# Recommender kernel: pair product and outer-weight sum read one input from PSUM, row numbers made up front, 512 gathers written out without the gate

### What is the reference?

```python
emb = tables[jnp.arange(F)[None, :], sparse]
Lz = jnp.einsum('bfe,dfe->bd', emb, Wz) + bz
inner = jnp.einsum('bie,bje->bij', emb, emb)
Lp_inner = jnp.einsum('bij,dij->bd', inner, Wpi) + bpi
s = emb.sum(axis=1)
outer = s[:, :, None] * s[:, None, :]
Lp_outer = jnp.einsum('bij,dij->bd', outer, Wpo) + bpo
L1 = Lz + Lp_inner + Lp_outer + B1
deep_x = jnp.concatenate([L1, dense], axis=1)
h = jnp.tanh(deep_x @ W1 + b1)
h = jnp.tanh(h @ W2 + b2)
out = (h @ W3 + b3)[:, 0]
```

### What does the change do?

- Pair product: a new TensorE matmul with a 64x128 pattern of two identity matrices (`stack2`) writes the sums, doubled over the partitions, to PSUM (`ps_s`). The multiplication reads that and `s_rot` from SBUF. The sums are kept once (`s_now`, two copies instead of four) and stored to DRAM twice.
- Outer-weight sum: in eight pieces during tile 0. ScalarE copies a piece of `wpo_mirror` to `ps_s`, VectorE adds it to `wpo_sb`.
- Row numbers: all 512 columns in `rows_all`, the first tile's first; no `row_no`, no copies, no gate. The gathers are written out, without a loop, and from tile 2 on each quarter waits for the transposes of the same quarter two tiles earlier.
- `ps_t` has one buffer instead of two. The load of `base_sb` moves to ScalarE's DMA queue.

```diff
         def _(pool):
-            def gather_next(t, parity):
-                pool.wait_ge(row_no_ready, t + 1)
-                nc.gpsimd.tensor_tensor(pool_gate_out[:], pool_gate_in[:], pool_gate_in[:],
-                                        ALU.add).then_inc(gate_cleared, 1)
-                gather(parity)
-            with pool.Fori(0, NT // 2 - 1) as u:
-                gather_next(u * 2 + 2, 0)
-                gather_next(u * 2 + 3, 1)
+            for t in range(NT):
+                for j in range(NQ):
+                    if t == 0 and j == 0:
+                        pool.wait_ge(first_rows_ready, 1)
+                    if t == 1 and j == 0:
+                        pool.wait_ge(all_rows_ready, 1)
+                    if t >= 2:
+                        pool.wait_ge(transposed, quarter(t - 2, j))
+                    for c in range(j * CQ, (j + 1) * CQ):
+                        n = t * CALLS + c
+                        nc.gpsimd.indirect_dma_start(
+                            out=emb[:, t % 2, c, :], out_offset=None, in_=rows,
+                            in_offset=bass.IndirectOffsetOnAxis(ap=rows_all[:, n:n + 1], axis=0),
+                        ).then_inc(gathered[t % 2][j], DMA_INC)
...
             def transposes(t, parity, use, j):
-                if not (isinstance(t, int) and t == 0 and j < 2):
-                    pe.wait_ge(embT_ready, quarter(t, j - 2))
+                if not (isinstance(t, int) and t == 0 and j == 0):
+                    pe.wait_ge(embT_ready, quarter(t, j - 1))
...
+            def double_sums(t):
+                pe.wait_ge(s_ready, t + 1)
+                nc.tensor.matmul(ps_s[:, 0:TB], stack_sb[:], s_now[:],
+                                 start=True, stop=True).then_inc(s_doubled, 1)
...
                 before = 1 - parity
+                double_sums(t - 1)
                 contract_linear(t - 1, before, 0, LIN1)
...
             def form_pairs(t):
                 dve.wait_ge(rot_loaded, (t * 2 + 2) * DMA_INC)
-                nc.vector.tensor_tensor(pairs[:, 0:NR - 1, :], s_rot[:, 0:NR - 1, :],
-                                        s_twice[:].unsqueeze(1).to_broadcast([P, NR - 1, TB]), ALU.mult)
-                nc.vector.tensor_tensor(pairs[0:E, NR - 1, :], s_rot[0:E, NR - 1, :], s_twice[0:E, :],
+                dve.wait_ge(s_doubled, t + 1)
+                nc.vector.tensor_tensor(pairs[:, 0:NR - 1, :],
+                                        ps_s[:, 0:TB].unsqueeze(1).to_broadcast([P, NR - 1, TB]),
+                                        s_rot[:, 0:NR - 1, :], ALU.mult)
+                nc.vector.tensor_tensor(pairs[0:E, NR - 1, :], ps_s[0:E, 0:TB], s_rot[0:E, NR - 1, :],
                                         ALU.mult).then_inc(pairs_ready, 1)
...
+            def add_mirror(g):
+                dve.wait_ge(mirror_staged, g + 1)
+                staged = ps_s[:].rearrange("p (c d) -> p c d", c=2)
+                if g == 0:
+                    nc.vector.tensor_tensor(wpo_sb[0:E, 1, :], staged[0:E, 1, :], wpo_sb[0:E, 1, :], ALU.add)
+                    last = nc.vector.tensor_tensor(wpo_sb[E:P, 0:2, :], staged[E:P], wpo_sb[E:P, 0:2, :], ALU.add)
+                else:
+                    last = nc.vector.tensor_tensor(wpo_sb[:, 2 * g:2 * g + 2, :], staged,
+                                                   wpo_sb[:, 2 * g:2 * g + 2, :], ALU.add)
+                last.then_inc(mirror_added, 1)
...
-            nc.vector.tensor_tensor(wpo_sb[0:E, 1:NR - 1, :], wpo_sb[0:E, 1:NR - 1, :],
-                                    wpo_mirror[0:E, 1:NR - 1, :], ALU.add).then_inc(wpo_summed, 1)
-            nc.vector.tensor_tensor(wpo_sb[E:P, 0:NR - 1, :], wpo_sb[E:P, 0:NR - 1, :],
-                                    wpo_mirror[E:P, 0:NR - 1, :], ALU.add).then_inc(wpo_summed, 1)
+                if j == 1:
+                    dve.wait_ge(wpo_loaded, 2 * DMA_INC)
+                    for g in range(NR // 4):
+                        add_mirror(g)
+                if j == 2:
+                    for g in range(NR // 4, NR // 2):
+                        add_mirror(g)
...
+            def stage_mirror(g):
+                if g > 0:
+                    act.wait_ge(mirror_added, g)
+                nc.scalar.copy(ps_s[:], wpo_mirror[:, 2 * g:2 * g + 2, :].rearrange("p c d -> p (c d)")
+                               ).then_inc(mirror_staged, 1)
```

More of the change, by code:

```diff
@@ L32, in build_rec @@
 def build_rec(nc, sparse_t, dense_t, tables, wz_t, wpi_t, wpo_a, wpo_b, w1, w2, w3,
-              bias_cols, b3, ident, field_base, out):
+              bias_cols, b3, ident, stack2, field_base, out):
     F, V, E = tables.shape
@@ L80, in build_rec @@
         tanh_warm = sb("tanh_warm", [P, 1])
+        stack_sb = sb("stack_sb", [E, P])
         raw = sb("raw", [P, NT * CALLS], I32)
@@ L85, in build_rec @@
         rows_all = sb("rows_all", [P, NT * CALLS], I32)
-        row_no = sb("row_no", [P, 2, CALLS], I32)
-        pool_gate_in = sb("pool_gate_in", [P, 1], I32)
-        pool_gate_out = sb("pool_gate_out", [P, 1], I32)
         emb = sb("emb", [P, 2, CALLS, E])
@@ L94, in build_rec @@
         s_half = sb("s_half", [P, NQ, SQ])
-        s_twice = sb("s_twice", [P, TB])
+        s_now = sb("s_now", [E, TB])
         s_rot = sb("s_rot", [P, NR, TB])
@@ L101, in build_rec @@
         s_dram = nc.dram_tensor("s_scratch", [P, TB], F32, kind="Internal").ap()
-        ps_t = pb("ps_t", [P, 2, PQ * P])
+        ps_t = pb("ps_t", [P, PQ * P])
+        ps_s = pb("ps_s", [P, PQ * P])
         ps_g = pb("ps_g", [P, 2, CQ, P])
@@ L120, in build_rec @@
         bias_step = sem("bias_step")
-        wpo_summed = sem("wpo_summed")
-        row_no_ready = sem("row_no_ready")
-        gate_cleared = sem("gate_cleared")
+        first_rows_ready = sem("first_rows_ready")
+        all_rows_ready = sem("all_rows_ready")
+        mirror_staged = sem("mirror_staged")
+        mirror_added = sem("mirror_added")
         gathered = [[sem(f"gathered{b}{j}") for j in range(NQ)] for b in range(2)]
@@ L132, in build_rec @@
         s_ready = sem("s_ready")
+        s_doubled = sem("s_doubled")
         s_stored = sem("s_stored")
@@ L155, in _ @@
             sp.dma_start(raw[:, 0:CALLS], sparse_t[:, 0:CALLS]).then_inc(raw_loaded, DMA_INC)
-            sp.dma_start(base_sb[:], field_base).then_inc(base_loaded, DMA_INC)
             sp.dma_start(raw[:, CALLS:], sparse_t[:, CALLS:]).then_inc(raw_rest_loaded, DMA_INC)
             sp.dma_start(id_sb[:], ident).then_inc(id_loaded, DMA_INC)
+            sp.dma_start(stack_sb[:], stack2).then_inc(id_loaded, DMA_INC)
             sp.dma_start(bias_sb[:], bias_cols).then_inc(bias_loaded, DMA_INC)
@@ L173, in _ @@
                 sp.wait_ge(s_ready, t + 1)
-                sp.dma_start(s_dram, s_twice[:]).then_inc(s_stored, DMA_INC)
-                sp.wait_ge(s_stored, (t + 1) * DMA_INC)
+                for h in range(2):
+                    sp.dma_start(s_dram[h * E:(h + 1) * E, :], s_now[:]).then_inc(s_stored, DMA_INC)
+                sp.wait_ge(s_stored, (t + 1) * (2 * DMA_INC))
                 for h in range(2):
@@ L216, in transposes @@
                 pe.wait_ge(gathered[parity][j], use * (CQ * DMA_INC))
-                if not (isinstance(t, int) and t == 0 and j < 2):
-                    pe.wait_ge(embT_ready, quarter(t, j - 2))
+                if not (isinstance(t, int) and t == 0 and j == 0):
+                    pe.wait_ge(embT_ready, quarter(t, j - 1))
                 for k in range(PQ):
                     c = j * CQ + 2 * k
-                    mm = nc.tensor.transpose(ps_t[:, j % 2, k * P:(k + 1) * P],
+                    mm = nc.tensor.transpose(ps_t[:, k * P:(k + 1) * P],
                                              emb[:, parity, c:c + 2, :].rearrange("p c e -> p (c e)"), id_sb[:])
@@ L313, in step @@
                 layer3(t - 1)
-            pe.wait_ge(id_loaded, DMA_INC)
+            pe.wait_ge(id_loaded, 2 * DMA_INC)
             for j in range(NQ):
@@ L320, in _ @@
             pe.wait_ge(wpi_loaded, DMA_INC)
-            pe.wait_ge(wpo_summed, 2)
+            pe.wait_ge(mirror_added, NR // 2)
             pe.wait_ge(mlp_loaded, 6 * DMA_INC)
@@ L327, in _ @@
             t, parity = NT - 1, 1
+            double_sums(t)
             contract_linear(t, parity, 0, LIN)
@@ L346, in _, with number_rows @@
         def _(dve):
-            def bound_rows(lo, hi, done):
+            def number_rows(lo, hi):
                 nc.vector.tensor_scalar(bounded[:, lo:hi], raw[:, lo:hi], float(-V), float(V - 1),
                                         ALU.max, ALU.min).then_inc(rows_step, 1)
-                dve.wait_ge(rows_step, done + 1)
-                nc.vector.tensor_scalar(from_end[:, lo:hi], bounded[:, lo:hi], 0.0, float(V),
+                nc.vector.tensor_scalar(from_end[:, lo:hi], raw[:, lo:hi], 0.0, float(V),
                                         ALU.is_lt, ALU.mult).then_inc(rows_step, 1)
-                dve.wait_ge(rows_step, done + 2)
```

(50 more changed lines are left out.)

### What does the profiler show before the change?

One profiled execution on the slowest core, in us unless ns is written; L12 is line 12 of the kernel. 1 busy time (PEld: TensorE's weight loads), 2 busy tenths in 40 slices (PEclk: granted clock), 3 DMA queues, 4 the chain that ended last, 5 costly groups with the idle time before them and its releaser, 6 DMA issues.

```text
span 707.2 us, 11244 instructions
## 1 busy us (share of the span) xinstructions
PE 542.5 (77%) x4192; PEld 495.0 (70%) x4192; DVE 299.5 (42%) x794; ACT 322.9 (46%) x834; POOL 515.3 (73%) x531
## 2 busy tenths in 40 slices
PE   0335978787877877887887886977889688877887
PEld 0225868687776867777686875867778687877886
DVE  1355535433433543444454433544435254534340
ACT  0450645525444553545545444553536356444440
POOL 5778777777777777777777777777777777777700
PEclk9999979789899988979799898998879798998998
DMA  8614141141514114141321414123151412314130
GB/s 312 212 32 78 25 85 33 31 85 27 89 26 87 28 30 85 26 91 23 63 52 30 84 27 92 24 56 59 26 89 26 91 22 55 62 26 89 28 72 0
DMA packets 55058, 43.83 MB, mean 62 GB/s; under 512 B 9699, under 2 KB 46323, under 8 KB 54515
## 3 DMA queue, kind: packets, MB, share of 16 engines
q1 hardware_dynamic: 38660, 26.84, 17.8%
q0 software_dynamic: 16384, 16.81, 11.5%
HBM read 42.56 MB, written 1.06 MB: 62 GB/s over the span
## 4 chain that ended last, share of the span: by engine, by line
POOL 73%; issue 22%; PE 3%; DMA 1%; ACT 1%; POOLq 0%; DVE 0%; SPq 0%; DVEq 0%
POOL emb L189 72%; PE ps_l L263 1%; PE ps_l L245 1%; PE ps_l L254 1%; POOL pool_gate_out L198 0%; ACT linT L472 0%; DMA emb<-tables,row_no 0%; DMA base_sb<-field_base 0%; PE ps_mlp L275 0%; PE ps_mlp L282 0%; POOLq L53 0%; PE ps_mlp L288 0%; POOLq L208 0%; PE ps_mlp L272 0%; PE ps_t L222 0%
## 5 line engine op out<-in xcount | busy, mean ns | idle before, releaser
L189 POOL DMA_INDIRECT emb<-tables,row_no x512 | 512.2, 1000 | 157.2 <-issue 153.6
L472 ACT COPY linT<-embT 64x256 f32<-64x256 f32 x256 | 162.9, 636 | 302.4 <-DVE embT L390 300.1
L390 DVE COPY embT<-ps_t 128x512 f32<-128x512 f32 x64 | 44.3, 692 | 292.8 <-PE ps_t L222 292.8
L245 PE MATMUL ps_l<-linT,wz_sb 128*128 128x128 f32 x1024 | 158.6, 328 | 11.5 <-DVE wpo_sb L446 11.4
L245 PEld LDWEIGHTS ps_l<-linT,wz_sb 128*128 128x128 f32 x1024 | 153.8, 242 | 17.5 <-issue 17.5
L342 ACT COPY gram<-ps_g 32x64 f32<-32x64 f32 x512 | 136.9, 267 | 54.0 <-PE ps_g L234 47.8
L342 DVE COPY gram<-ps_g 32x64 f32<-32x64 f32 x512 | 135.8, 265 | 41.1 <-PE ps_g L234 35.0
L222 PE MATMUL ps_t<-id_sb,emb 128*128 128x128 f32 x256 | 49.8, 326 | 127.6 <-DMA emb<-tables,row_no 127.6
L263 PE MATMUL ps_l<-pairs,wpo_sb 128*128 128x128 f32 (+1 forms) x1088 | 145.8, 292 | 0.0
L263 PEld LDWEIGHTS ps_l<-pairs,wpo_sb 128*128 128x128 f32 (+1 forms) x1088 | 136.1, 202 | 7.6
L222 PEld LDWEIGHTS ps_t<-id_sb,emb 128*128 128x128 f32 x256 | 32.8, 162 | 137.1 <-DMA emb<-tables,row_no 79.8
(11 more groups left out here) (27 smaller groups left out, 103.0 us busy)
## 6 DMA issues: line engine op xcount, KB each, us to landing
s_rot<-s_scratch SPq DMA_DIRECT2D x16, 544.0 KB, 5.8
emb<-tables,row_no POOLq DMA_INDIRECT x512, 2.4
s_rot<-s_scratch SPq DMA_DIRECT2D x16, 512.0 KB, 8.0
wpo_sb<-wpo_a SPq DMA_DIRECT2D x1, 2176.0 KB, 16.6
wpo_mirror<-wpo_b SPq DMA_DIRECT2D x1, 2176.0 KB, 21.9
wz_sb<-wz_t SPq DMA_DIRECT2D x1, 2048.0 KB, 8.8
wpi_sb<-wpi_t SPq DMA_DIRECT2D x1, 1024.0 KB, 11.2
s_scratch<-s_twice SPq DMA_DIRECT2D x16, 64.0 KB
```

The source lines that it names most:

```text
L189: nc.gpsimd.indirect_dma_start(out=emb[:, parity, c, :], out_offset=None, in_=rows, in_offset=bass.IndirectOffsetOnAxis(ap=row_no[:, parit ...
L245: nc.tensor.matmul(ps_l1[:, d, :], wz_sb[:, f, d * P:(d + 1) * P], linT[:, parity, f, :], start=(i == 0), stop=False)
L390: nc.vector.tensor_copy(embT[:, j, :], ps_t[:, j % 2, :]).then_inc(embT_ready, 1)
L472: last = nc.scalar.copy(linT[g * E:(g + 1) * E, parity, :, c0:c0 + SQ], src)
```

### How fast was the old version?

| | |
|---|---|
| time, median of 3 runs | 710.61 us (710.36 to 713.89) |
| span of the profiled execution | 707.2 us |
| mean granted TensorE clock | 0.879 of full speed |
| TensorE busy | 542.5 us (77%) |
| GpSimd busy | 515.3 us (73%) |
| ScalarE busy | 322.9 us (46%) |
| VectorE busy | 299.5 us (42%) |
| DMA, mean | 62 GB/s |

### What was expected?

The prediction took GpSimd's 512 back-to-back gathers to set the end. From 710.6 us it took 28 us of stretching and 2 us of gates, giving 680.6 us; predicted 680.5 us, range 677 to 687.

### Faster or slower?

New time over old: 0.958, so faster.

The changed kernel takes 680.78 us (median of 4 runs, 679.91 to 681.50) against 711.12 us (4 runs, 710.36 to 713.89): a ratio of 0.958, 95% interval 0.955 to 0.960. The span went from 707.2 to 678.9 us; the profiled execution after took 680.72 us by its own time, 1.8 us more than its span.

What follows compares the result with a forecast made beforehand.

Steps and rivals of the forecast that it cites:

- The exclusive port: GpSimd's gathers beside VectorE operations: two SBUF inputs give VectorE exclusive use of an SBUF port, holding a gather until the operation ends.
- the step: Pair products and outer-weight sums on VectorE: with one input in PSUM, the exclusive use of the SBUF port should go.
- Stretching: GpSimd's 512 gathers beside VectorE operations: 28 us to go, 6 us at outer-weight sums and 22 us at 15 pair products.
- The gates: Between GpSimd's gathers: each gate makes gather to gather 1.41 us instead of 1.25, so 14 x 0.16 = 2 us go.
- instruction loading: GpSimd's written-out gathers: strongest way to the other side, 0.06 us more for each of 512 gathers, 31 us back, 712 us.
- The staging in tile 0: TensorE in tile 0: delayed by a few us, which the wait in later tiles takes up.
- The work after the last gather: Transposes, contractions and the small network at the end: 33 us (673.9 to 707.2) that stay.
- the new matmul: TensorE's added matmul for the doubled sums: hides behind the sums' way through DRAM; no size given.

### Why was the prediction right?

**The main cause.** The change made the kernel 30 us faster (711.12 to 680.78 us) because gathers no longer wait for VectorE. GpSimd's 512 gathers stand back to back on the path to the end, and each of the 17 large VectorE operations with both inputs in SBUF (two outer-weight sums, 15 pair products) held one gather up until the operation ended; with one input in PSUM none does. The mean gather went from 1000 to 945 ns, 28.6 us in all; the traced span shrank by 28.3 us. With the pair product alone put back to two SBUF inputs, and its length unchanged at 2.29 us, the kernel took 703.7 us, 22.9 us more than the changed one; with the outer-weight sum alone put back it took 686.7 us, 6.0 us more. The two make 28.9 of the 30.3 us; these medians come from two comparisons, in which the kernel before took 711.12 and 710.16 us.

**The exclusive port.** The prediction took the gathers to end when the VectorE operations do, and read from this that such an operation has an SBUF port to itself. The hold is borne out: 17 of 17 held gathers of the kernel before end 0.81 to 0.83 us after the operation's end (not at it), wherever in it they began. The shortest wait at a pair product was 0.9 us, the longest 2.0 us; this too shows a hold, not a slower pace. The runs show the hold and that it needs the second input in SBUF; that a port is what is held they don't show. That the step also works for an operation with two inputs, one of them in PSUM, was the part no row of before showed; the trace after does, with 945 ns for the mean of 512 gathers beside the same 2282 ns of pair product. The Trainium skill (SBUF — State Buffer, section "Who interferes with whom") says that a VectorE instruction with two SBUF inputs contends with a GpSimd instruction that reads SBUF, and one with at most one SBUF input outside the 2-port modes doesn't; the runs with large operations agree.

**The sizes.** Stretching was put at 28 us, with 6 us for the outer-weight sums and 22 us for the pair products. The traces differ by 28.6 us; within the trace of before 6.0 us lie at the outer-weight sums and 22.4 us at the pair products, and the kernels with one of them put back took 6.0 and 22.9 us more than the changed one. The gates were put at 2 us (14 x 0.16, from one gate); the gaps between gathers shrank by 1.5 us, as half of the gates cost only about 0.07 us. With the gathers alone changed and both sums left as they were, the kernel took 708.96 us, not distinguishable from 710.16 us (the interval allows at most 2.4 us less), so the loop, gate and copies explain at most a small part. The first gather starts 0.5 us earlier, which was not in the sum.

**The written-out gathers.** The feared cost of instruction loading, 0.06 us for each gather and 31 us in all, a figure that no row of before gave, didn't come: 0.30 us of issue before a gather, as before.

**Tile 0.** The staging in tile 0 was to delay TensorE there by a few us. Inside the tile it did: VectorE adds the pieces ahead of its copies, TensorE waits 6.5 and 7.1 us for two of these, and its last Gram matmuls start at 53.5 us instead of 47.8 us. But TensorE had waited 11.4 us for the large sums after them, began tile 1's contractions at 61.3 us, and now begins them at 56.1 us, so over tile 0 as a whole it gains 5.3 us, which the prediction left out. Neither shows at the end, as GpSimd sets that.

**What was wrong, with little weight.** The work after the last gather was to stay at 33 us, with the new matmul hidden behind the sums' way through DRAM. It is 35.6 us in the profiled execution. The matmul does not hide: it stands ahead of the linear contraction in TensorE's order, and that contraction starts 7.1 us after the last gather's end instead of 6.2 us. The contraction then met a mean granted clock of 0.85 instead of 1.00 (1.1 us), and the last layers took some 0.3 us more. This length varies by itself: with the gathers alone changed, and no such matmul, it was 35.0 us, and over the six traces 33.3 to 36.3 us.

**Where luck helped.** The forecast of 680.5 us lies within 0.3 us of the measured 680.78 us, closer than its terms were. It took what it subtracted from a trace of 707.2 us of span, about 709.0 us of time (an estimate, with the 1.8 us between span and time of the changed kernel), but subtracted it from the median of 710.6 us. Those 1.6 us, the 0.6 us too little for stretching and the 0.5 us of the earlier first gather made the sum too high, 2.7 us together; the 2.3 us more after the last gather and the 0.5 us too much for the gates made it too low, 2.8 us together, and the two nearly cancel. What the working earned is a gain of about 30 us and where it comes from, not the agreement to a few tenths.

### What carries over to other kernels?

Where GpSimd's gathers set the end, look in the timeline for gathers longer than the rest, and at what VectorE does beside them: if the ends keep a constant distance, it is a hold, and its whole price is on the path. Move one input of the VectorE operation to PSUM, even at the price of a small matmul or a ScalarE copy (shown here for float32 `tensor_tensor`); VectorE's own time doesn't change (2282 ns for the pair product either way), so an engine table shows no reason to do it. Cutting the operation into pieces isn't a safe substitute: with the pair product from SBUF in 16 pieces the kernel took 696.4 us, which saved 7.3 of the 22.9 us.

### What did the runs show that was not expected?

- A chain of 16 small operations of 128x128 with two SBUF inputs, about 3.3 us long, held a gather to the end of the whole chain in 11 of 15 tiles (the longest took 2.92 us instead of 0.945) and none in 4. Gathers that began in the chain's first 1.25 us got through everywhere, with 0.11 us lost at most. Yet after the one large product the waiting gather went ahead although a small product of 64x128 with two SBUF inputs followed at once. The kernels here don't tell why.
- The hold makes the time uneven. The kernel before ranged over 5.0 us in 17 runs (708.08 to 713.12), the changed one over 1.6 us in 4 (679.91 to 681.50), and with the pair product alone put back it was 6.4 us in 8 runs (699.37 to 705.76). A gather that starts just after the product waits 2.1 us, one that starts near its middle 0.9 us, and in the trace the kernel with the gathers alone changed lost 33.3 us where the kernel before lost 28.7 us. That this is the whole reason for the wider range is argued, not shown.
- With one large operation only the gather paid: the pair product took 2.28 to 2.30 us whether a gather waited for it or ran beside it, even where the gather had started 0.06 us before it. With the 16 pieces VectorE paid a little too: 3.39 to 3.42 us in the four tiles where every gather got through, 3.32 to 3.33 us in the others.
